# Cross-attention: maximum scores, shift and keys in another order on the matmul queue

### What does this kernel compute?

```python
x = layernorm(x + self_attention(x))                    # (32, 56, 256), 16 heads of 16, causal, rotary
# cross-attention: the keys and the values are both ctx, (32, 1500, 256)
scores = einsum('bhqd,bhkd->bhqk', qh, kh) / sqrt(16)   # 32 x 16 x 56 x 1500
scores = where(ki <= qi + (1500 - 56), scores, -10000.0)
attn = softmax(scores, axis=-1)
x = layernorm(x + einsum('bhqk,bhkd->bhqd', attn, vh))
x = layernorm(x + mixture_of_experts_with_low_rank_updates(x))   # top 2 of 8
```

### What was edited?

In the 20 of a pair's 24 rounds in which h % 6 is not 0, both maximum scores are issued first, then the wait for the exponential that frees the two score banks, then the two shift matmuls, which now open the accumulation (start), then all eight key matmuls, the last of which close it and signal ScalarE. In the rounds h = 0 and 6 of each batch the order stays. (NU is 3.)

```diff
@@ -728,21 +728,26 @@
                                                    aT[:, slot, :, :].rearrange("p b n -> p (b n)"), C("ident"))
                     last.then_inc(s_at, 1)
 
+                def bank_read(i, par, h):
+
+                    if not (i == 0 and par == 0 and h < 2):
+                        pe.wait_ge(s_ex, i * 2 * HR + par * HR + h - 1)
+
                 def keys(i, par, h, tiles):
 
                     k, rr, g = half_round(h)
-                    if tiles[0] == 0 and not (i == 0 and par == 0 and h < 2):
-
-                        pe.wait_ge(s_ex, i * 2 * HR + par * HR + h - 1)
                     o = scores_at(g)
                     for t in tiles:
                         for j in range(PG):
                             rows = slice(32 * (PG * rr + j), 32 * (PG * rr + j) + 32)
                             at = (g * 4 + t) * KT
-                            nc.tensor.matmul(
+                            last = nc.tensor.matmul(
                                 ps[0:KT, 2 * (h % 2) + j, o + t * PR:o + (t + 1) * PR], cT[rows, par, k, at:at + KT],
-                                qbd[rows, par, k, :, :].rearrange("p h n -> p (h n)"), start=(t == 0), stop=False,
+                                qbd[rows, par, k, :, :].rearrange("p h n -> p (h n)"),
+                                start=(t == 0 and h % (2 * NU) == 0), stop=(t == 3 and h % (2 * NU) > 0),
                                 skip_group_check=True)
+                            if t == 3 and h % (2 * NU) > 0:
+                                last.then_inc(s_ma, 1)
 
                 def shift(i, par, h):
 
@@ -752,8 +757,11 @@
                     for j in range(PG):
                         rows = slice(32 * (PG * rr + j), 32 * (PG * rr + j) + 32)
                         lo, n = (0 if g == 0 else T), RG * PR + (T if g < 2 else 0)
-                        nc.tensor.matmul(ps[0:KT, 2 * (h % 2) + j, 0:n], sel_low[rows, :], mT[rows, k, lo:lo + n],
-                                         start=False, stop=True, skip_group_check=True).then_inc(s_ma, 1)
+                        first = h % (2 * NU) > 0
+                        last = nc.tensor.matmul(ps[0:KT, 2 * (h % 2) + j, 0:n], sel_low[rows, :], mT[rows, k, lo:lo + n],
+                                                start=first, stop=not first, skip_group_check=True)
+                        if not first:
+                            last.then_inc(s_ma, 1)
 
                 def values(i, par, h):
 
@@ -786,11 +794,21 @@
                             scored = not (last_body and par == 1 and h >= LEAD)
                             if scored:
                                 maxima_scores(i, par, h, 0)
-                            keys(i, par, h, range(1))
-                            if scored:
-                                maxima_scores(i, par, h, 1)
-                            keys(i, par, h, range(1, 4))
-                            shift(i, par, h)
+                            if h % (2 * NU) > 0:
+                                if scored:
+                                    maxima_scores(i, par, h, 1)
+                            bank_read(i, par, h)
+                            if h % (2 * NU) > 0:
+
+                                shift(i, par, h)
+                                keys(i, par, h, range(4))
+                            else:
+
+                                keys(i, par, h, range(1))
+                                if scored:
+                                    maxima_scores(i, par, h, 1)
+                                keys(i, par, h, range(1, 4))
+                                shift(i, par, h)
                             if h >= LAG:
                                 values(i, par, h - LAG)
                             elif not (first and par == 0):
```

### What does the profiler show before the change?

The page is one execution under the profiler, slowest core; times in us unless marked ns, Lnnn a source line. Parts: engine busy times, 40 slices in busy tenths (PEclk is TensorE's granted clock), DMA queues, the critical chain, the costliest instruction groups (busy, mean ns, idle before and its releaser), DMA issues. The chain is left out here.

```text
span 1189.8 us, 52719 instructions
## 1 busy us (share of the span) xinstructions
PE 1151.4 (97%) x23164; PEld 821.6 (69%) x23164; DVE 799.1 (67%) x2090; ACT 538.0 (45%) x764; POOL 382.9 (32%) x773
## 2 busy tenths in 40 slices
PE   6999899999999999999999999999997999999997
PEld 3566488888888888888888888888884545445443
DVE  3699578888888888888888888788852131514224
ACT  1455155555555555555555555555552231212110
POOL 2576423222322322232223223222301442434343
PEclk9999699999999999999999999999997999999999
DMA  8500045455544454455545445444300000000000
GB/s 242 141 6 2 2 124 144 130 145 171 159 134 137 138 146 138 142 144 154 140 132 147 132 132 145 134 135 132 83 4 1 1 1 1 16 1 8 8 5 28
DMA packets 90833, 112.53 MB, mean 95 GB/s; under 512 B 10429, under 2 KB 89469, under 8 KB 90621
## 3 DMA queue, kind: packets, MB, share of 16 engines
q1 hardware_dynamic: 90620, 109.30, 32.5%
HBM read 107.45 MB, written 1.84 MB: 92 GB/s over the span
## 5 line engine op out<-in xcount | busy, mean ns | idle before, releaser
L830 DVE TENSOR_REDUCE mx<-ps 112x1 f32<-112x500 f32 (+1 forms) x768 | 487.5, 655 | 125.3 <-PE ps L712 119.1
L951 ACT ACTIVATE probsT<-ps 125x1008 f32<-125x1008 f32 (+1 forms) x384 | 376.0, 979 | 322.3 <-PE ps L755 322.3
L712 PE MATMUL ps<-ctxT,qbd 32*112 32x500 f32 x1536 | 456.8, 637 | 3.3 <-POOL qbd L625 2.2
L742 PE MATMUL ps<-qbd,ctxT 32*125 32x112 f32 x6144 | 440.5, 281 | 0.0
L742 PEld LDWEIGHTS ps<-qbd,ctxT 32*125 32x125 f32 x6144 | 370.1, 184 | 1.3 <-issue 0.5
L775 PEld LDWEIGHTS ps<-probsT,ctx_ones 125*32 125x32 f32 x12288 | 174.3, 109 | 90.0 <-issue 90.0
L775 PE MATMUL ps<-probsT,ctx_ones 125*32 125x56 f32 x12288 | 231.4, 216 | 1.6 <-issue 1.6
L755 PE MATMUL ps<-mT,sel_masked 32*125 32x504 f32 (+1 forms) x768 | 180.7, 464 | 0.0
L712 PEld LDWEIGHTS ps<-ctxT,qbd 32*112 32x112 f32 x1536 | 133.4, 173 | 44.9 <-DVE mx L830 10.8
L635 POOL TENSOR_TENSOR nm_split<-nm,unit 112x4 fp32r<-112x4 f32 x64 | 13.2, 206 | 456.9 <-DVE nm L841 456.9
L1424 DVE TENSOR_TENSOR gated<-silu,ps 128x448 f32<-128x448 f32 (+1 forms) x48 | 29.8, 621 | 137.5 <-ACT silu L1329 137.4
(11 more groups left out here) (134 smaller groups left out, 1046.0 us busy)
## 6 DMA issues: line engine op xcount, KB each, us to landing
ctxT<-in_ctxT SPq DMA_DIRECT2D x192, 250.0 KB, 4.8
ctxN<-in_ctx SPq DMA_DIRECT2D x32, 1500.0 KB
xT<-in_xT SPq DMA_DIRECT2D x4, 448.0 KB, 6.8
X<-in_x SPq DMA_DIRECT2D x2, 896.0 KB
out<-out_rows SPq DMA_DIRECT2D x32, 56.0 KB
w<-in_w13T SPq DMA_DIRECT2D x1, 1536.0 KB, 7.8
b<-in_b13T SPq DMA_DIRECT2D x8, 96.0 KB, 3.5
w<-in_w2T SPq DMA_DIRECT2D x1, 640.0 KB, 5.6
```

The costliest lines, as they stand in the source:

```text
L712: nc.tensor.matmul(ps[0:PR, bank, 0:UN], qbd[rows, npar, k, :, :].rearrange("p h n -> p (h n)"), cT[rows, npar, k, u * UN:(u + 1) * UN], s ...
L742: nc.tensor.matmul(ps[0:KT, 2 * (h % 2) + j, o + t * PR:o + (t + 1) * PR], cT[rows, par, k, at:at + KT], qbd[rows, par, k, :, :].rearrange ...
L830: nc.vector.reduce_max(mx[:, p, u:u + 1], ps[0:PR, bank, 0:free], AX.X).then_inc(s_mx, 1)
L951: nc.scalar.activation(pT[:, h % 6, :, 0:cols], ps[0:KT, bank:bank + 2, 0:cols], ACT.Exp).then_inc(s_ex, 1)
```

### What were the times without the change?

| | |
|---|---|
| time, median of 3 (lowest to highest) | 1190.25 us (1189.92 to 1193.0) |
| the profiled execution: its time, its span | 1191.62 us, 1189.8 us |
| busy, share of the span: PE, PEld | 97%, 69% |
| busy, share of the span: DVE, ACT, POOL | 67%, 45%, 32% |
| matmuls of L712, L742, L755, L775: busy us | 456.8, 440.5, 180.7, 231.4 |
| idle of PE ahead of L712, L742, L755, L775: us | 3.3, 0.0, 0.0, 1.6 |
| idle of DVE ahead of L830: us, mostly behind PE L712 | 125.3 |

### What was expected?

The prediction took TensorE to bound the cross-attention. A gain of 23 us in plain rounds, less 10 for the ring's wait and 3 for VectorE's loop, left 10 us less: 1180 us, with a range of 1166 to 1196.

### Faster or slower?

Change in run time: +0.8%.

The changed kernel took 1200.56 us (median of 4, 1200.0 to 1202.38) against 1191.2 us before (1189.92 to 1193.0): a ratio of 1.008 with a 95% interval of 1.0061 to 1.0099. It is slower by 9.4 us; 1180 us was forecast.

A forecast was written before the change was run, and what follows sets the result against it.

The forecast's parts named there:

- TensorE bounds the cross-attention: Throughout the cross-attention: TensorE was taken as the limit, idle hardly anywhere; the change removes no matmul.
- A gain of about 0.09 us: Plain rounds, h % 3 = 1 or 2: 1.28 us up to the values falls to 1.17 to 1.2; 256 rounds, 23 us.
- 0.03 + 0.40 + 2 x 0.37 us: Forecast length of a plain round up to the values with the shift first: 1.17 to 1.2 us.
- the 0.37 read off the rows: Plain round before the change: time of the last eight key passes, four per row group, 607.89 to 608.26 us.
- the 0.38 to 0.40 read as the shift's price: Plain round: 0.38 us for the shift after the keys before the change, 0.40 in the forecast sum.
- the opening key passes have no weights loaded ahead: Plain round: why the first eight key passes take 0.53 us; with the shift first, their weights load under it.
- A loss of 0.16 us behind the ring's wait: Rounds h = 3 and 9: shift and keys behind the wait, 0.3 + 1.2 instead of some 1.34 us; 64 rounds, 10 us.
- VectorE's loop: Plain rounds: 1.13 us to the block plus at least 0.62 for its reduction, about the shortened round; eats perhaps 3 us.
- The named way to the other side: Opening loss moves behind the shift, no gain, 0.25 us wait paid in 64 rounds: about 1206 us; slower by over 0.3%: 0.20.
- the one round that was read: Round h = 9 before the change: second maximum score waits for VectorE until 609.42 us, 0.25 behind the first.

### Why was the prediction wrong?

The main cause of the outcome is the wait for the ring of three PSUM banks that the maximum scores go through: one may start only when VectorE has read the block three before it. With both maximum scores ahead, the second one stands at that wait, and shift and keys, which need nothing from VectorE, wait in line behind it. Moving only the maximum scores ahead, with the shift left last, gave 1203.29 us; keeping the shift first but putting the second maximum score back behind the first keys gave 1187.81 us, against 1191.02 us for the kernel before beside them: 12.3 us lost by the one half of the change and 3.2 us won by the other. With VectorE's reduction shortened from 656 to 404 ns (it left out half of each block) the changed order took 1183.89 us and the order of before 1184.35 us.

Point by point:

- That TensorE bounds the cross-attention was right, and it still does. Its busy share stayed at 97%, which is why the page shows no idle time for a loss of 9.4 us.
- A gain of about 0.09 us was forecast in each of the 256 rounds with h % 3 = 1 or 2 (a round is one h, here from its first matmul to the first of its values), 23 us in all, since with the shift first the keys' weights would load under it. This step failed. The eight rounds of a pair with h % 3 = 1 gained 0.008 us each (1.305 to 1.297), and those with h % 3 = 2 lost 0.02, all of it to the ring's wait: with the reduction shortened they too gained 0.008 (1.281 to 1.273). The sum in it was 0.03 + 0.40 + 2 x 0.37 us for start, shift and keys. In the changed kernel a round with h % 3 = 1 has 0.01 to the shift, 0.33 from there to the first key pass, 0.75 from the first to the last key pass (0.095 and six times 0.109), and 0.20 from the start of the last pass to the values: 1.29. The term that was left out is the last 0.20. The kernel before hid it: there the shift started 0.04 us after the start of the last key pass, so the 0.37 read off the rows ended before the last pass did, and the 0.38 to 0.40 read as the shift's price held a tail that the keys have as well when they come last.
- That the opening key passes have no weights loaded ahead, and that the shift ahead of them cures this, was right: the gap between the first and the second key pass fell from 0.198 to 0.095 us. But the opening load only changed hands. The shift's own weights now have nothing to load under: in a round of the changed kernel its load starts at 610.67 us, right with the round, and the keys' first load at 610.77. So 0.105 us came back at the keys (from the first pass to the last 0.754 instead of 0.859 us) and 0.098 went to the shift: ahead of the keys it delays their first pass by 0.339 us, while behind them it had made the way from the last key pass to the values only 0.241 us longer (0.439 instead of 0.198). The later key passes of a row group, 0.109 us apart before and after, could not be shortened by the order. The Trainium skill, page "TensorE: Matmul & The Clock Gate", section "LDWEIGHTS (loading the stationary operand)", has the load time go with the number of weight columns, P / 1.2 ns, an estimate of 104 ns for 125 columns. The trace agrees with 109 ns from pass to pass, unchanged when half the moving columns were left out; a single load is recorded as 184 ns.
- A loss of 0.16 us behind the ring's wait was forecast in each of 64 rounds, 10 us: right in mechanism, and near in size partly by luck. The rounds h = 3 and 9 lost 0.119 us each (1.325 to 1.444), 7.6 us in all. The forecast had a wait of 0.3 us and a round of 1.2; on the average the second maximum score started 0.155 us behind the first, and without the wait a round took 1.297. The two misses offset each other.
- That VectorE's loop would eat perhaps 3 us more in the other rounds, since they would get shorter, came near in size, though they did not get shorter: shift and keys now stood behind the wait there too. It took about 4 us, 0.02 in each of 112 rounds with h % 3 = 2 (2.2 us) and 0.13 in each of 16 rounds, h = 5 of a pair's second batch (2.1 us), where the second maximum score had waited for VectorE before the change too. With the reduction shortened to 404 ns both kinds of round fell to 1.27 us under the changed order.
- The named way to the other side, 1206 us with no gain and the ring's wait of 0.25 us paid in full, is what happened in kind. In those 64 rounds the wait added about half of the 0.25 us: it averaged some 0.15 us, not the 0.25 of the one round that was read, and the kernel before had already lost 0.02 to it.

So the costs were sized about right, 13 us forecast and some 12 measured, and of the gain of 23 us about 1 us was left.

### What carries over to other kernels?

In an in-order queue, put an instruction that waits for another engine behind work that doesn't, not ahead of it: the kernel before did so by issuing the keys of tile 0 between the two maximum scores, and that was worth 12 us here (1191.02 against 1203.29 us). When steps on one resource change places, count from the first start to the last end. A start-to-start time gives the tail to whoever happens to be last, and here the opening load fell to whoever was first: exchanging the two moved both and saved 0.008 us a round.

### What did the runs show of the hardware?

- A float32 matmul of the program is two passes (1536 rows of L712 for 768 matmuls), and the passes of later instructions overtake the second one where the row group differs: in a round of the changed kernel the second passes of the maximum scores start at 611.17 us, later than keys that stand behind them in the program and started at 611.00. For these float32 passes on different row groups the order of starts is thus not the order of the program. The Trainium skill, page "TensorE: Matmul & The Clock Gate", section "The mechanism", has matmuls start and end strictly in program order. The trace shows otherwise here, by 0.17 us.
- Key passes of 32 rows by 125 weight columns followed each other every 0.109 us on a row group, with 112 moving columns and with 56. Only the first gap behind the shift went with the moving columns, 0.095 and 0.049 us.
- In all kernels of this case the granted clock stood at 0.50 (the level of 1.2 GHz) between 128 and 150 us, ahead of the cross-attention's first values. With all 112 columns it was at 1.00 (2.4 GHz) from 160 us on. With 56 instead of 112 columns moved by the key matmuls it stayed at 0.50 past 400 us and was at 1.00 from 500 us, although TensorE counted as busy 100% on both sides of the rise and issued the same kinds of rounds. That is one run, and why the clock stayed low there, and why it came back, is not settled here.
